# A fused block of scan and mixture of experts on one core: engine orders in a chunk changed, dense experts for the last two chunks

## The edit

In the loop, GpSimd's order changes: the gathers of a chunk are split in two halves (k = 6 and 8), h_res moves to k = 5, the first norm's roots to k = 7, the addition to base to k = 9, dtx to k = 11 and the first half of b_rows to k = 14. VectorE takes the moments of x at k = 7 and normalises at k = 9. ScalarE does gelu of batch 0 ahead of the copy of batch 1. At the start, VectorE clears c_diag at once and does chunk 0's moments and normalisation ahead of the gates. The rounds end with the scan; for chunks 14 and 15 all nine experts (the shared one and eight) are computed for every token from weights loaded once into a part of the decay buffer, and VectorE adds them up by the tokens' shares, which are zero for experts not taken.

```diff
-ROUNDS = range(-2, CH + 3)
+ROUNDS = range(-2, CH)
+DENSE = (CH - 2, CH - 1)
+ORDER = [(q, e) for q in DENSE for e in range(EX)]
...
 # sync
+                if c == CH - 1:
+                    sp.wait_ge(decay_turned, HALVES * (T * c + SPT))
+                    for e in range(E):
+                        sp.dma_start(w_dense[:, e, :], w_ffn[e + 1]).then_inc(dense_in, 16)
...
 # gpsimd
-                    if k == 5 and moe:                       # 8 gathers
-                    if k == 7 and prep:                      # dtx, then b_half(0, c + 1)
-                    if k == 8 and post:                      # inverse_root of mv2
-                    if k == 8 and ffn:                       # base + x2
-                    if k == 9 and norm:                      # inverse_root of mv1
-                    if k == 9 and prep:                      # h_res
+                    if k == 5 and prep:                      # h_res
+                    if k == 6 and moe:                       # gather(q, 0)
+                    if k == 7 and norm:                      # inverse_root of mv1
+                    if k == 7 and post:                      # inverse_root of mv2
+                    if k == 8 and moe:                       # gather(c - 3, 1)
+                    if k == 9 and ffn:                       # base + x2
                     if k == 11 and norm:                     # h * scale_a + shift_a
+                    if k == 11 and prep:                     # dtx
+                    if k == 14 and prep:                     # b_half(0, c + 1)
...
 # scalar
                     if k == 9 and ffn:
+                        gelu(0, c)
                         keep_slots(1, c)
-                        gelu(0, c)
...
+            def dense_gelus(n):
...
+                for f in range(FT):
+                    act.wait_ge(dense_up[f], n + 1)
+                    nc.scalar.activation(hid[:, n % HBUF, f, :], dense_bank(n, f), ACT.Gelu).then_inc(dense_gelu[f], 1)
...
 # vector
+            nc.vector.memset(c_diag[:, :, :], 0.0).then_inc(diag_clear, 1)
...
+            dve.wait_ge(x_loaded, LOADS)
+            moments(x_in, bn1, mv1, NT + 1, mv1_done)
...
+            dve.wait_ge(rstd1_done, 1)
+            normalise(h, x_in, mv1, rstd1, NT + 1, xn_done)
             dve.wait_ge(mod_ready, 1)
...
+                    if k == 7 and norm and c > -2:           # moments of x_in
-                    if k == 9 and norm:                      # moments of x_in
-                    if k == 11 and norm:                     # normalise h
+                    if k == 9 and norm and c > -2:           # normalise h
-                    if k == 9 and c == -2:
-                        nc.vector.memset(c_diag[:, :, :], 0.0).then_inc(diag_clear, 1)
...
+            def read_dense(n):
+                q, e = ORDER[n]
+                bank = scan_ps[:, n % 2, :].rearrange("p (j d) -> p j d", d=D)
...
+                    for j in range(NT):
+                        last = nc.vector.scalar_tensor_tensor(out=acc[:, j, :], in0=bank[:, j, :],
+                                                              scalar=cw[:, j, e - 1:e], in1=acc[:, j, :],
+                                                              op0=ALU.mult, op1=ALU.add)
+                    last.then_inc(dense_read, 1)
...
 # tensor
+            def dense_products(n):
...
+                for f in range(FT):
+                    if n >= 2:
+                        pe.wait_ge(dense_gelu[f], n - 1)
+                    nc.tensor.matmul(dense_bank(n, f), w[:, f * P:(f + 1) * P], h2_t[:, :],
+                                     start=True, stop=True).then_inc(dense_up[f], 1)
+            def dense_down(n):
...
+                for j in range(NT):
+                    for f in range(FT):
+                        last = nc.tensor.matmul(scan_ps[:, n % 2, j * D:(j + 1) * D], hid[:, n % HBUF, f, j * P:(j + 1) * P],
+                                                w[:, F + f * D:F + (f + 1) * D], start=(f == 0), stop=(f == FT - 1))
+                last.then_inc(dense_full, 1)
+            read_out(T - 1, CH - 1)
+            use("down3", CH)
+            dense_products(0)
+            use("turn_y", CH)
+            dense_products(1)
+            dense_down(0)
+            use("proj", CH)
+            for n in range(2, EX):
+                dense_products(n)
+                dense_down(n - 1)
+            use("turn2", CH)
+            dense_down(EX - 1)
+            dense_products(EX)
+            dense_products(EX + 1)
+            use("logits", CH)
+            dense_down(EX)
+            for n in range(EX + 2, 2 * EX):
+                dense_products(n)
+                dense_down(n - 1)
+            dense_down(2 * EX - 1)
```

More of the change, by code:

```diff
@@ L90 @@
 USES = {s: sum(u[2] == s for u in WORK) for s in STAGES}
-ROUNDS = range(-2, CH + 3)
+ROUNDS = range(-2, CH)
+TAIL = ("down3", "turn_y", "proj", "turn2", "logits")
+DENSE = (CH - 2, CH - 1)
+ORDER = [(q, e) for q in DENSE for e in range(EX)]
 def active(stage, c):
@@ L104, in work_count @@
 def work_count(name, c):
+    if c == CH:
+        return work_before(CH) + 1 + TAIL.index(name)
     n = 0
@@ L336, in adaln_block @@
         half_weighed = sem("half_weighed")
+        dense_in = sem("dense_in")
+        dense_up = [sem(f"dense_up{f}") for f in range(FT)]
+        dense_gelu = [sem(f"dense_gelu{f}") for f in range(FT)]
+        dense_full = sem("dense_full")
+        dense_read = sem("dense_read")
+        pick_step = sem("pick_step")
+        last_step = sem("last_step")
         base_step = sem("base_step")
@@ L414, in store_slots, with store_out @@
                              yo[:, m % 2, :, :]).then_inc(yo_stored[m % 2], 16)
+            def store_out(q):
+                for t in range(SPT):
+                    sp.dma_start(out_steps[q, t], base[rows(t), q % 2, :, :]).then_inc(stored, 16)
             def body(c):
@@ L449, in body @@
                     sp.wait_ge(final_step, 2 * (q + 1))
-                    for t in range(SPT):
-                        sp.dma_start(out_steps[q, t], base[rows(t), q % 2, :, :]).then_inc(stored, 16)
+                    store_out(q)
             macros(body)
+            q = CH - 3
+            store_slots(2, q)
+            store_slots(3, q)
+            sp.wait_ge(final_step, 2 * (q + 1))
+            store_out(q)
+            sp.wait_ge(stored, MOVES * (q + 1))
+            sp.wait_ge(final_step, 2 * (q + 2))
+            store_out(q + 1)
+            sp.wait_ge(last_step, 2)
+            store_out(q + 2)
             sp.wait_ge(stored, MOVES * CH)
+        CONSTS = 3 + 1 + 3
+        CLIPPED = 3 + 1 + 5 + E + 2 + E * PER + BATCHES * PER + 1
         @block.gpsimd
@@ L585, in body @@
                                                 out_b_row[:, :, :].broadcast_to([P, NT, D]), ALU.add).then_inc(h_res_done, 1)
+                    if k == 6 and moe:
+                        q = c - 3
+                        pool.wait_ge(yo_stored[0], 32 * (q + 1))
+                        pool.wait_ge(yo_stored[1], 32 * (q + 1))
+                        if q >= 1:
+                            pool.wait_ge(final_step, 2 * q)
+                        gather(q, 0)
+                    if k == 7 and norm:
+                        inverse_root(mv1[:, :, 1], ve1, rstd1, NT + 1, mv1_done, ve1_done, rstd1_done, c + 2, NT + 1)
+                    if k == 7 and post:
+                        q = c - 1
+                        inverse_root(mv2[:, :, 1], ve2, rstd2, NT, mv2_done, ve2_done, rstd2_done, q, NT)
+                    if k == 8 and moe:
+                        gather(c - 3, 1)
+                    if k == 9 and ffn:
+                        q = c - 2
+                        pool.wait_ge(x2_step, 3 * (q + 1))
+                        pool.wait_ge(base_step, 2 * q + 1)
+                        nc.gpsimd.tensor_tensor(base[:, q % 2, :, :], base[:, q % 2, :, :], x2[:, :, :],
+                                                ALU.add).then_inc(base_step, 1)
                     if k == 10:
@@ L610, in body @@
                                                 ALU.add).then_inc(h_done, 1)
+                    if k == 11 and prep:
+                        q = c + 1
+                        pool.wait_ge(dt_done, q + 1)
+                        if later or q >= 1:
+                            pool.wait_ge(work_full, work_count("dtx1", c))
+                        nc.gpsimd.tensor_tensor(dtx[:, :], dt[:, q % 2, :], xs[:, :], ALU.mult).then_inc(dtx_done, 1)
                     if k == 12 and post:
@@ L635, in _ @@
             macros(body)
+            q = CH - 1
+            pool.wait_ge(yo_stored[0], 32 * (q - 1))
+            pool.wait_ge(yo_stored[1], 32 * (q - 1))
+            pool.wait_ge(final_step, 2 * (q - 2))
+            gather(q - 2, 0)
+            pool.wait_ge(x2_step, 3 * q)
+            pool.wait_ge(base_step, 2 * (q - 1) + 1)
```

(201 more changed lines are left out.)

56 lines of the change are left out of this document (18 added, 38 removed).

## The computation

```python
# x: 32 sequences x 256 steps x 128 channels; N = 32 states; E = 8 experts, 2 taken
h = layernorm(x) * (1 + ca) + sa
xz = h @ in_w.T + in_b;  xs = silu(conv4(xz[:128]) + conv_b);  z = xz[128:]
dt = clip(softplus(xs @ dt_w.T + dt_b), 0.001, 0.2)
state = clip(state * exp(dt * A) + dt * B * xs, -10, 10)      # step after step, 256 steps
y = sum_n C * state
x = x + ga * (layernorm(y * silu(z) @ out_w.T + out_b + h) * ln_g + ln_beta)
h = layernorm(x) * (1 + cb) + sb
probs = softmax(h @ Wg);  top 2 of 8, their shares sum to 1
moe = sum_e share_e * (gelu(h @ Wu[e]) @ Wd[e])               # zero for experts not taken
shared = gelu(h @ W1) @ W2
out = x + gb * (shared + moe)
```

## Where the time went without the edit

| what | before |
|---|---|
| time, median of 3 (lowest to highest) | 1324.71 us (1320.43 to 1325.65) |
| the profiled execution's own time | 1325.64 us |
| its span | 1323.4 us |
| PE busy | 1138.0 us (86%) |
| DVE busy | 1011.3 us (76%) |
| ACT busy | 830.7 us (63%) |
| POOL busy | 818.3 us (62%) |
| mean DMA rate | 103 GB/s |

### One profiled run, no edit

How to read it: one execution, slowest core, us unless ns; L and a number is a source line. 1 busy time by engine, 2 the same in 40 slices (tenths; PEclk the granted TensorE clock), 3 DMA queues, 4 the chain that set the end, 5 groups by cost and what they waited for, 6 DMA issues and landing times.

```text
span 1323.4 us, 36709 instructions
## 1 busy us (share of the span) xinstructions
PE 1138.0 (86%) x13860; PEld 907.9 (69%) x13860; DVE 1011.3 (76%) x2503; ACT 830.7 (63%) x1661; POOL 818.3 (62%) x749
## 2 busy tenths in 40 slices
PE   1399889999999998999999898999999999994642
PEld 0176666877777777777687777777786877784542
DVE  4177889798989888888889798888888887873300
ACT  1674836776767677676767676776777776542421
POOL 1643456476777768585766677685867575435443
PEclk9998999999999999999999999999999999996976
DMA  4000003343342424343433425143444343435452
GB/s 120 17 2 10 2 18 113 105 129 106 106 144 72 148 62 154 90 129 114 136 114 117 117 82 157 51 148 90 133 116 129 105 129 103 127 109 152 124 174 60
DMA packets 148128, 136.08 MB, mean 103 GB/s; under 512 B 15088, under 2 KB 110832, under 8 KB 147952
## 3 DMA queue, kind: packets, MB, share of 16 engines
q1 hardware_dynamic: 138464, 116.27, 29.4%
q0 software_dynamic: 8192, 16.79, 4.2%
q10 hardware_dynamic: 1296, 0.68, 0.2%
HBM read 102.23 MB, written 31.46 MB: 101 GB/s over the span
## 4 chain that ended last, share of the span: by engine, by line
PE 64%; DVE 16%; issue 7%; ACT 6%; POOL 4%; DMA 2%; SPq 0%; DVEq 0%; POOLq 0%; ACTq 0%
PE scan_ps L1185 16%; PE scan_ps L1205 12%; PE up_ps L1335 9%; PE work L1292 9%; PE y_ps L1224 7%; PE work L1231 5%; DVE state L906 5%; DVE h L870 3%; DVE scan_ps L897 2%; ACT L679 2%; ACT decay L668 2%; POOL slots_in L542 1%; PE work L1253 1%; PE work L1260 1%; PE work L1282 1%
## 5 line engine op out<-in xcount | busy, mean ns | idle before, releaser
L668 ACT ACTIVATE decay<-dt,neg_a 128x256 f32<-128x256 f32 x1024 | 425.1, 497 | 1.1 <-DVE dt L936 0.5
L906 DVE TENSOR_SCALAR state<-scan_ps 128x512 f32<-128x512 f32 x512 | 329.2, 684 | 76.8 <-PE scan_ps L1205 73.4
L897 DVE TENSOR_TENSOR scan_ps<-scan_ps,state 128x512 f32<-128x512 f32 x512 | 332.2, 694 | 59.1 <-PE scan_ps L1185 55.5
L1185 PE MATMUL scan_ps<-ident,decay 128*128 128x128 f32 x2048 | 298.2, 283 | 32.6 <-DVE state L906 27.3
L1185 PEld LDWEIGHTS scan_ps<-ident,decay 128*128 128x128 f32 x2048 | 226.0, 143 | 90.3 <-DVE state L906 66.8
L1205 PE MATMUL scan_ps<-dtx_tok,b_rows 32*128 32x128 f32 x4096 | 219.6, 297 | 8.2 <-DVE scan_ps L897 7.9
L1205 PEld LDWEIGHTS scan_ps<-dtx_tok,b_rows 32*128 32x128 f32 x4096 | 167.9, 186 | 81.3 <-DVE scan_ps L897 58.9
L542 POOL DMA_INDIRECT slots_in<-h,place x128 | 127.2, 994 | 94.1 <-issue 48.2
L1335 PE MATMUL up_ps<-xg_t,w_batch 128*128 128x128 f32 x1024 | 134.7, 287 | 41.0 <-ACT hid L679 36.3
L1224 PE MATMUL y_ps<-state,c_diag 128*32 128x128 f32 x4096 | 165.8, 280 | 0.0
L555 POOL DMA_INDIRECT yg<-slots_out,place x128 | 122.0, 953 | 67.4 <-issue 42.1
(11 more groups left out here) (147 smaller groups left out, 1426.2 us busy)
## 6 DMA issues: line engine op xcount, KB each, us to landing
w_batch<-in_w_ffn SPq DMA_DIRECT2D x256, 256.0 KB
xg<-slots_in SPq DMA_DIRECT2D x64, 256.0 KB
slots_out<-yo SPq DMA_DIRECT2D x64, 256.0 KB, 3.5
x_in<-in_x SPq DMA_DIRECT2D x64, 64.0 KB, 2.3
x_res<-in_x SPq DMA_DIRECT2D x64, 64.0 KB, 3.6
out_y<-base SPq DMA_DIRECT2D x64, 64.0 KB, 1.8
slots_in<-xg SPq DMA_DIRECT2D x4, 512.0 KB, 5.8
slots_in<-h,place POOLq DMA_INDIRECT x128
```

The lines of the kernel that those rows point to most:

```text
L668: nc.scalar.activation(decay[:, groups, n, :], dt[:, q % 2, tokens].rearrange("p (g b) -> p g b", b=BQ), ACT.Exp, scale=neg_a[:, n:n + 1]) ...
L897: nc.vector.tensor_tensor(half_of(i), half_of(i), rows_of_state(k + 1, i), ALU.mult).then_inc(decayed, 1)
L906: nc.vector.tensor_scalar(rows_of_state(k, i), half_of(i), -CLIP, CLIP, ALU.max, ALU.min).then_inc(state_done, 1)
L1185: last = nc.tensor.matmul(scan_ps[:, g // 2, g % 2 * D:(g % 2 + 1) * D], decay[:, at // BQ, :, :].rearrange("p n b -> p (n b)"), ident[:, ...
```

## Timing with the edit

The kernel now needs 5.2% less time.

The changed kernel takes 1255.53 us (median of 4 runs, 1254.28 to 1256.81) against 1325.0 for the kernel before in the same comparison: a ratio of 0.948, 95% interval 0.946 to 0.951. The profiled execution took 1254.28 us; its span is 1252.5.

A forecast was written before the change was run, and what follows sets the result against it. The prediction took serial waits at start-up, in the chunk loop and in the routed end as the time to save: 1324.7 - 47 (end) - 18 (loop) - 5 (start) = 1255 us, range 1236 to 1277, faster 0.96.

The forecast's parts named there:

- The end: Behind the scan's last read-out: dense experts for chunks 14 and 15 replace routed rounds, 85 us against 132, so 47 less.
- The start: Ahead of h: clearing c_diag (3.47 us) and the moments (0.77) leave the chain, h then follows the gates; about 5 us.
- The loop: Chunk loop: from TensorE's gelu wait and VectorE's waits for GpSimd's roots, 1.3 us in each of 14 chunks, 18 us.
- The rival for a slower kernel: GpSimd's order delays the scan 5 us in 16 chunks (80 us), 18 experts at lower clock give back 35; about 1369; slower 0.02.

## Looking back

### Why the prediction was right, and which of its terms were not

The kernel became 69.5 us faster (1325.0 to 1255.5), and 1255 was predicted with 1236 to 1277 as the range. The main cause is the dense end: behind the last read-out of the scan 132.0 us passed before and 74.5 after. With the old end alone put back into the changed kernel it took 1304.8 us, so the end is worth 49 us there, since with the new orders the old end is only 126.0 us long. With the old orders put back in the loop and the dense end kept, 74.5 us follow the read-out as well, so against the kernel before the dense end gives the whole 57.5 us.

The end. The prediction's mechanism was that slots, scatters, gathers and weight loads, each waiting for the one before, give way to plain TensorE work. It holds: in the old end, put back alone, TensorE is busy for 60.0 of 126 us and waits 22.8 us for slots alone, at a granted clock of 0.56 and 0.71 in its two emptiest stretches; in the dense one it is busy for 68.4 of 75 us, at 0.95 to 1.00. The term was mis-sized: 85 us were predicted for the dense end from 1.95 and 2.02 us for the two products of an expert, 3.97 a pair; the pairs follow each other at 3.51 us, because each product's row lasts about 0.17 us into the next one, and the rows of the dense end are 1.88 and 1.95 us. Over 18 pairs that is 8 of the 10.5 us by which the end was shorter than forecast. So 47 us were forecast and 57.5 came.

The start. 5 us were forecast from the clearing of c_diag and the moments that leave the chain; the first decay multiplication came at 60.4 in place of 65.5 us. The clearing did leave the chain; the moments stayed on it, ahead of the gates.

The loop. This term was wrong: 18 us were forecast, 8.3 came in the two traces, and with the old orders put back alone in the loop the kernel took 1260.8 us, which makes them worth 5. The step that failed is "Of that, and of VectorE's waits for GpSimd's roots behind the gathers, I count 1.3 us in each of 14 chunks". It takes parts of two waits together as one saving. In fact they ran side by side: in step 10 of a chunk TensorE waited 1.82 us for gelu while VectorE was late with the normalisation, so either alone held the step. With gelu first and GpSimd's and VectorE's old orders the kernel took 1256.2 us, about 5 less than without; with their new orders and gelu last it took 1282.2, 27 more than with gelu first. Together the moves took 3.4 us off steps 10 and 11 of a chunk, more than twice the 1.3 that were counted.

And the sum had no price in it for the moves. Two of them gave 2.95 of these 3.4 us back. The moments of x went from step 9, where a TensorE product of 2 us hid them, to step 7, where only a product of 0.98 us stands beside the scan: TensorE waits 1.51 us there in place of 0.26, and in 5 of the 16 chunks its granted clock fell to 1.2 GHz behind that wait, which cost about 7 us in all. In the mean steps 7 and 8 grew by 1.65 us. With the first norm alone moved back, the kernel took 1236.0 us, about 19 less than the changed kernel, and its trace has no such fall. And b_rows went to step 14, beside VectorE's shares, where two operations of 0.16 us became 1.39 and 1.62: step 14 grew by 1.3 us. With one wait that lets those operations go first, the kernel took 1239.1 us, 16 less. The two were not tried together.

The rival for a slower kernel had GpSimd's strict order make the scan wait 5 us a chunk and the dense experts run at the lower clock. Of the first half something came, 1.3 us a chunk in step 14, though by VectorE being held beside GpSimd rather than by GpSimd's lateness; the second did not: the granted clock of the dense end was 0.95 to 1.00.

The total was thus right partly by luck: the end gave 10 us more than forecast, and the loop 10 less.

### What to carry to other kernels

Where a small amount of work at the end goes through a chain of transfers, doing nearly twice the products for it (here nine pairs of 512 rows a chunk in place of five) can be shorter, since TensorE here then hardly waited and kept its clock; price it by the spacing of such products in a row, not by the duration of one. Two waits that end in the same step are not a sum: take both away, or expect little from either. Before an operation of GpSimd or VectorE is moved, look in the new step for what is busy there: for the product that would hide it, and for the small operations on SBUF that would run beside it.

### What the runs showed of the hardware

VectorE's TENSOR_SCALAR and TENSOR_TENSOR on 128 x 4 elements in SBUF took 1.39 and 1.62 us beside GpSimd's multiplication into b_rows (1.9 us each) and 0.16 without it, 1.38 and 1.61 in the mean of 11; its clip from PSUM kept 1.29 us for two. This is held time, not slower work: in 13 chunks each ended within 0.03 us of the end of a GpSimd operation, and with one wait that puts GpSimd behind them they took 0.16 again. It is found by comparing the mean duration of a group between two kernels, as its idle time shows nothing. The normalisations point the same way, though the cause was not tried alone: 353 ns in the changed kernel and 786 in the old order with gelu first, for the same shape.

In the changed kernel TensorE waits 1.51 us in step 7 of a chunk for the scan's clip on VectorE. In 5 of 16 chunks its granted clock fell from 2.4 to 1.2 GHz behind this wait, and steps 7 and 8 took 10.8 to 11.0 us in place of 9.57. In the kernel before, where the wait is 0.26 us, no fall came in those chunks.
